# Two 64-row low-rank matmuls issued as a pair in place of two 128-row ones half full of zeros

## The diff under test

The zeros are gone. `low_st` now holds the weights of an even chunk in rows 0 to 63 and those of the odd chunk after it in rows 64 to 127. The queue of SyncE copies the 64 rows of `z_st` by a DMA from partitions 64 to 127 into partitions 0 to 63 for each tile. `hidden` of an even chunk issues its four ternary matmuls, then two low-rank matmuls with 64 rows each: one on rows 0 to 63 that ends the even chunk's bank, one on rows 64 to 127 that starts the odd chunk's bank. `hidden` of the odd chunk then has only its four ternary matmuls. The pair waits for the read of both banks. In the preparation one set of four transposes and one copy by ScalarE fall away.

```diff
-        low_st = sb("low_st", [P, HID], F32R)
+        low_st = sb("low_st", [P, H // 2, P], F32R)
...
+            def z_copy(i, k):
+                sp.wait_ge(zl_done, at(i, 1, 1))
+                sp.dma_start(z_st[0:PR, k % 2, :].bitcast(F32), z_st[PR:P, k % 2, :].bitcast(F32)
+                             ).then_inc(z_copied[k % 2], 16)
+
+            z_copy(0, 0)
+
             def tile_steps(i, k):
+                if not is_tile(i, NT - 1):
+                    z_copy(i + 1, k + 1)
...
-            pool.memset(low_rep[:, :, 0:PR], 0.0).then_inc(zeros_ready, 1)
-            pool.memset(z_st[0:PR, :, :].bitcast(F32), 0.0).then_inc(zeros_ready, 1)
...
             def hidden(i, k, h):
-                pe.wait_ge(r_done, at(i, H, h - 1))
-                if h == 0:
-                    pe.wait_ge(zl_done, at(i, 1, 1))
-                dst = p_bank[h % 2][:, :]
+                odd = h % 2
+                if not odd:
+                    pe.wait_ge(r_done, at(i, H, h - 1))
                 cols = slice(h * P, (h + 1) * P)
                 for kd in range(KD):
                     for m in (xT_h, xT_l):
-                        pe.matmul(dst, tern1[:, kd, cols], m[:, k % 2, kd, :], start=(kd == 0 and m is xT_h), stop=False)
-                pe.matmul(dst, low_st[:, cols], z_st[:, k % 2, :], start=False, stop=True).then_inc(p_ready, 1)
+                        ins = pe.matmul(p_bank[odd][:, :], tern1[:, kd, cols], m[:, k % 2, kd, :],
+                                        start=(not odd and kd == 0 and m is xT_h),
+                                        stop=(odd == 1 and kd == KD - 1 and m is xT_l))
+                if odd:
+                    ins.then_inc(p_ready, 1)
+                    return
+                if h == 0:
+                    pe.wait_ge(zl_done, at(i, 1, 1))
+                    pe.wait_ge(z_copied[k % 2], ring_dma(i, k % 2, 2))
+                pe.wait_ge(r_done, at(i, H, h))
+                pe.matmul(p_bank[0][:, :], low_st[0:PR, h // 2, :], z_st[0:PR, k % 2, :],
+                          start=False, stop=True).then_inc(p_ready, 1)
+                pe.matmul(p_bank[1][:, :], low_st[PR:P, h // 2, :], z_st[PR:P, k % 2, :], start=True, stop=False)
```

More of the change, by code:

```diff
@@ L134, in build @@
         low_hr = sb("low_hr", [P, H, R], F32R)
-        low_rep = sb("low_rep", [P, H, P])
+        low_rep = sb("low_rep", [P, H // 2, P])
         xbuf = sb("xbuf", [P, UNROLL, CH, D])
@@ L181, in build @@
         ident_ready = sem("ident_ready")
-        zeros_ready = sem("zeros_ready")
         abs1_done = sem("abs1_done")
@@ L218, in build @@
         zl_done = sem("zl_done")
+        z_copied = [sem(f"z_copied{n}") for n in range(2)]
         decay_ready = sem("decay_ready")
@@ L238, in build @@
         added = sem("added")
-        prep_banks = [bank[n] for n in (0, 1, 2, 3, 7, 0, 0, 1, 2, 3, 7, 1, 2, 3, 2, 3, 2, 3)]
+        prep_banks = [bank[n] for n in (0, 1, 2, 3, 7, 0, 0, 1, 2, 3, 7, 2, 3, 2, 3, 2, 3)]
         readers = ["act",
@@ L247, in build @@
                    "act", "act", "act", "act",
-                   "act", "act",
+                   "act",
                    "act",
@@ L252, in build @@
         V_STEP, WT_STEP, U_STEP, WTB_STEP, LOW_STEP, T1_STEP, LST_STEP, WFT_STEP, T2_STEP, WF_STEP = (
-            0, 1, 2, 4, 5, 6, 10, 12, 13, 17)
+            0, 1, 2, 4, 5, 6, 10, 11, 12, 16)
         def prep_bank(step):
@@ L497, in _ @@
                 act.activation(tern1[:, n // 2, (n % 2) * TOK:(n % 2 + 1) * TOK], b[:, :], ACT.Copy).then_inc(prep_act, 1)
-            for n in range(2):
-                b = written(LST_STEP + n)
-                act.activation(low_st[:, n * TOK:(n + 1) * TOK], b[:, :], ACT.Copy).then_inc(prep_act, 1)
+            b = written(LST_STEP)
+            act.activation(low_st[:, :, :], b[:, :].rearrange("p (a b) -> p a b", a=H // 2), ACT.Copy).then_inc(prep_act, 1)
             decay_low(0)
@@ L696, in _ @@
             dve.wait_ge(low_h_done, 1)
-            dve.wait_ge(zeros_ready, 1)
+            pairs = low_rep[:, :, :].rearrange("p a (two c) -> p (a two) c", two=2)
             for n in range(4):
-                cols = slice(PR + n * R, PR + (n + 1) * R)
+                cols = slice(n * R, (n + 1) * R)
                 if n % 2 == 0:
-                    ins = dve.tensor_copy(low_rep[:, :, cols], low_hr[:, :, :])
+                    ins = dve.tensor_copy(pairs[:, :, cols], low_hr[:, :, :])
                 else:
-                    ins = dve.tensor_tensor(low_rep[:, :, cols], low_nat[:, :, :], low_hr[:, :, :], ALU.subtract)
+                    ins = dve.tensor_tensor(pairs[:, :, cols], low_nat[:, :, :], low_hr[:, :, :], ALU.subtract)
             ins.then_inc(low_ready, 1)
@@ L900, in _ @@
             pe.wait_ge(low_ready, 1)
[L901 to L905, removed]
+            b = claim(LST_STEP)
+            for m in range(4):
+                ins = pe.transpose(b[:, m * P:(m + 1) * P], low_rep[:, m, :], ident[:, :])
+            ins.then_inc(prep_pe, 1)
             decay_product(0)
-            wait_read(pe, LST_STEP + 1)
-            pe.wait_ge(zeros_ready, 2)
+            wait_read(pe, LST_STEP)
             def second_layer_weights():
```

## What the kernel has to compute

```python
def _bitlinear(x, w_latent):
    scale = clip(mean(abs(w_latent), axis=1, keepdims=True), 1e-05, None)
    tern = clip(round(w_latent / scale), -1.0, 1.0)
    return x @ (tern * scale).T

xn = _layernorm(x)                                   # x: 16 x 1024 x 256
h = _bitlinear(xn, w_fc) + gate * (xn @ v.T @ fast_b.T @ u.T)   # 1024 hidden, rank 16
r = maximum(h, 0.0)
out = x + attn(xn) + _bitlinear(r * r, w_proj)       # attn: gated scan with 64 channels
```

## Baseline

| | before |
|---|---|
| time, median of three runs | 838.36 us |
| span of the profiled execution | 835.3 us |
| TensorE matmul busy | 809.6 us, 97% |
| VectorE busy | 647.6 us, 78% |
| ScalarE busy | 506.7 us, 61% |
| chain that ended last | TensorE 94% |
| low-rank matmuls (L822) | 256, mean 390 ns |

### One profiled run, no edit

The page is one execution under the profiler, slowest core; times in us unless marked ns, Lnnn a source line. Parts: engine busy times, 40 slices in busy tenths (PEclk is TensorE's granted clock), DMA queues, the critical chain, the costliest instruction groups (busy, mean ns, idle before and its releaser), DMA issues.

```text
span 835.3 us, 13538 instructions
## 1 busy us (share of the span) xinstructions
PE 809.6 (97%) x3794; PEld 665.7 (80%) x3794; DVE 647.6 (78%) x1196; ACT 506.7 (61%) x843; POOL 222.8 (27%) x753
## 2 busy tenths in 40 slices
PE   2889999999999999999999999999999999999997
PEld 2778888888888888888888888888888888888875
DVE  4768887778887777888777888777788877788764
ACT  3666665566666566666556666656666655666663
POOL 4342213333222333221333322233322133332100
PEclk9999999999999999999999999999999999999999
DMA  8000111110111110111111011111011111101001
GB/s 265 5 0 1 52 51 50 52 34 18 51 51 50 50 50 7 43 50 50 50 50 34 17 50 50 50 50 50 10 40 50 50 50 50 36 15 51 26 25 51
DMA packets 37946, 37.36 MB, mean 45 GB/s; under 512 B 2704, under 2 KB 37280, under 8 KB 37920
## 3 DMA queue, kind: packets, MB, share of 16 engines
q1 hardware_dynamic: 36000, 36.51, 13.5%
q10 hardware_dynamic: 1920, 0.54, 0.3%
HBM read 20.27 MB, written 16.78 MB: 44 GB/s over the span
## 4 chain that ended last, share of the span: by engine, by line
PE 94%; issue 2%; POOL 2%; DVE 1%; ACT 1%; DMA 0%; DVEq 0%; ACTq 0%; POOLq 0%
PE bank L828 27%; PE bank L821 27%; PE bank L761 21%; PE bank L822 7%; PE bank L774 4%; PE bank L842 3%; PE bank L803 1%; PE bank L804 1%; PE bank L794 1%; PE bank L793 1%; PE bank L892 0%; DVE xn L573 0%; POOL newton L361 0%; POOL newton L360 0%; PE bank L857 0%
## 5 line engine op out<-in xcount | busy, mean ns | idle before, releaser
L445 ACT ACTIVATE r_buf<-bank,s 128x512 f32<-128x512 f32 x256 | 176.5, 689 | 284.6 <-PE bank L822 283.0
L616 DVE CAST q_h<-q_buf 128x512 fp32r<-128x512 f32 x256 | 110.3, 431 | 152.0 <-ACT q_buf L451 150.3
L618 DVE TENSOR_TENSOR q_l<-q_buf,q_h 128x512 fp32r<-128x512 f32 x256 | 205.5, 803 | 8.8
L828 PE MATMUL bank<-q_h,tern 128*128 128x512 f32 x512 | 205.2, 401 | 0.8 <-DVE q_l L618 0.8
L821 PE MATMUL bank<-xT_h,tern 128*128 128x512 f32 x512 | 199.6, 390 | 0.3 <-ACT low_st L500 0.3
L828 PE MATMUL bank<-q_l,tern 128*128 128x512 f32 x512 | 199.8, 390 | 0.0
L821 PE MATMUL bank<-xT_l,tern 128*128 128x512 f32 x512 | 199.4, 389 | 0.0
L374 POOL TENSOR_TENSOR fg_l<-fg,fg_h 128x512 fp32r<-128x512 f32 x32 | 48.6, 1520 | 489.5 <-ACT fg_h L425 489.5
L451 ACT ACTIVATE q_buf<-r_buf 128x512 f32<-128x512 f32 x256 | 161.6, 631 | 10.9
L821 PEld LDWEIGHTS bank<-xT_h,tern 128*128 128x128 f32 x512 | 96.1, 188 | 21.3 <-ACT low_st L500 0.8
L821 PEld LDWEIGHTS bank<-xT_l,tern 128*128 128x128 f32 x512 | 96.1, 188 | 20.3
(11 more groups left out here) (138 smaller groups left out, 1144.1 us busy)
## 6 DMA issues: line engine op xcount, KB each, us to landing
xbuf<-L_attn_x SPq DMA_DIRECT2D x32, 512.0 KB, 4.3
out<-obuf SPq DMA_DIRECT2D x31, 512.0 KB, 3.0
wfc_nat<-L_ffn_w_fc SPq DMA_DIRECT2D x1, 1024.0 KB, 12.4
wpj_nat<-L_ffn_w_proj SPq DMA_DIRECT2D x1, 1024.0 KB, 9.5
wu_nat<-L_attn_W_U SPq DMA_DIRECT2D x1, 512.0 KB, 9.1
out<-obuf SPq DMA_DIRECT2D x2, 256.0 KB, 2.1
wv_all<-L_attn_W_V ACTq DMA_DIRECT2D x1, 256.0 KB, 5.6
wtop_nat<-L_attn_W_toP ACTq DMA_DIRECT2D x1, 128.0 KB, 6.9
```

The source lines that it names most:

```text
L445: act.activation(r_buf[:, h % 2, :], p_bank[h % 2][:, :], ACT.Relu, scale=s1[:, h:h + 1]).then_inc(r_done, 1)
L616: dve.tensor_copy(q_h[:, h % QR, :], q_buf[:, h % QR, :]).then_inc(qh_done, 1)
L618: dve.tensor_tensor(q_l[:, h % QR, :], q_buf[:, h % QR, :], q_h[:, h % QR, :], ALU.subtract).then_inc(ql_done, 1)
L828: ins = pe.matmul(y_bank[g][:, :], tern2[:, h, g * P:(g + 1) * P], m[:, h % QR, :], start=False, stop=(h == H - 1 and m is q_l))
```

## Timing with the edit

New time over old: 1.0192, so slower.

The kernel after took 854.03 us (median of four runs, 851.54 to 854.05) against 838.41 us for the kernel before on the same chip (837.58 to 838.65): a ratio of 1.0192, with a 95% interval of 1.0168 to 1.0216. The change costs 15.6 us, 1.9%.

The account below looks back on a forecast made before the run. The prediction took TensorE's issue order to bound the kernel. Each of 128 pairs was to take 1.09 us where 0.91 us stood, 0.18 us more, so 23 us on the path and 862 us, range 811 to 884.

Parts of the forecast that it names:

- The path: TensorE's issue order, 0.23 us per matmul: Whole kernel: TensorE's matmuls carry 94% of the chain; each costs the 0.23 us between starts, not its 0.39 us record.
- The array empties at a change of row shape: Into the pair: the array seems to empty first, about 0.32 us from the last 128-row matmul instead of 0.23.
- 0.32, then 0.43, then 0.34 us around a pair, 1.09 us in all: Last 128-row matmul to second one behind the pair: 0.32 + (0.50 - 0.07) + 0.34 = 1.09 us, against 0.91 before.
- The two halves overlap: The two 64-row matmuls of a pair run side by side; with free shape changes, 128 x 0.23 = 29 us saved.
- 128 x 0.18 = 23 us on the path, so 862 us: All 128 pairs: each takes 0.18 us more than the four distances before, 23 us on the path, so 862 us.
- no wait stands between the matmuls: TensorE's chain: ternary matmuls at 94% and low-rank ones at 7% follow each other with no wait between them.
- The copy and the second bank's ReLU are off the path: At the pair: z_st's copy is asked for half a tile early; the ReLU has a projection and four matmuls to finish in.
- The preparation loses a copy of 0.54 us, and the first pair may wait a microsecond or two for the DMA: Preparation and first pair: one 0.54 us copy falls away, while a DMA wait of a microsecond or two may come; small.
- The strongest way to the other side, 810 us with free changes of shape: At the pairs: 128 to 64 rows needs no emptying, full-pace overlap, near 810 us; chance of faster 0.31.
- The second other way, 838 us with neither overlap nor emptying: At the pairs: halves neither overlap nor empty the array, time stays at 838 us; chance of the same 0.09.

## Afterwards

### Why the prediction was right, and what its sum missed

The main cause of the loss of 15.6 us is the change of row shape. Twice per pair TensorE empties before it takes up matmuls of the other row count: the matmul behind such a change starts 0.32 us after the one ahead of it instead of 0.227. The first weight load behind each change, which elsewhere runs under the matmul ahead, runs in the open and adds 0.11 us to the next distance. Two changes make some 0.41 us per visit to the 64-row shape, against 0.227 us that one pair saves, so 0.18 us are lost on most of the 128 pairs. With the same order, waits and copy but all 128 rows the kernel took 836.61 us, against 837.86 us for the kernel before on that chip; with the 64-row matmuls not paired, so 256 visits, it took 938.15 us.

- *The path: TensorE's issue order, 0.23 us per matmul.* Right. TensorE is busy for 97% of the span before and after, and the distances between its starts account for most of the change: 0.50 us of the 0.58 us by which a tile grew.
- *The array empties at a change of row shape.* Right, though it was forecast from a single change, from 128 to 16 rows, in the preparation, where the matmuls stood 0.42 us apart. The weight load began 0.07 us before the modelled end of the matmul ahead there, and the same 0.07 us stands at the pair (400.67 against 400.74). A load that was only late, for want of its data, did not wait so long: in the kernel before, the one with cc_h began 0.14 us ahead of that end (435.46 against 435.60). This is what the Trainium skill states in "TensorEngine Tiling (Array Packing)", section Key Properties: "Changing tiling mode (not just tile) drains the TensorE". The runs agree: 0.32 us in place of 0.23, at every visit.
- *0.32, then 0.43, then 0.34 us around a pair, 1.09 us in all.* Right; the timeline has 0.32, 0.43 and 0.34 us.
- *The two halves overlap.* Right. They start within 0.01 us, and with the second matmul of each pair left out the kernel still took 852.54 us. The Trainium skill, "TensorE: Matmul & The Clock Gate", section The mechanism, says that matmuls on distinct groups of rows overlap; the trace agrees, with both starts at 400.67.
- *128 x 0.18 = 23 us on the path, so 862 us.* Too large by 7 to 8 us: the kernel after took 854.03 us. Two parts were left out. A quarter of the pairs stand ahead of transposes, which were never at the full pace behind a matmul: their eight take 0.79 us before and 0.85 us after, so the open load costs 0.055 us there and not 0.11, which is 2 us over 32 tiles. And the statement that no wait stands between the matmuls was wrong: TensorE's load unit waited 10.1 us for the scan's s_st ahead of the product with cc_h. That wait was slack for a slower tile; it shrank to 0.4 us in all, and the distances ahead of and behind the product with cc_h, 0.292 and 0.337 us before, became 0.238 and 0.234 us, 0.16 us less per tile. That is 5 us. When the pairs had all 128 rows the wait was back at 10.1 us, so it was the longer tile that took it up and not the new order. Together the sum becomes 16 us against the measured 15.6 us. That it comes so close is in part chance: the sum accounts for 0.50 us of the 0.58 us by which a tile grew. The 0.08 us left out are 2.6 us in 32 tiles, and small gains elsewhere, such as 0.8 us less before tile 1 in the profiled execution, stand against them.
- *The copy and the second bank's ReLU are off the path.* Right; with both kept and all 128 rows, nothing was lost (836.61 us).
- *The preparation loses a copy of 0.54 us, and the first pair may wait a microsecond or two for the DMA.* Neither shows in the time. The first pair starts 0.33 us after the matmul before it, like all others. The first matmul of `hidden` comes 1.47 us earlier than before (35.05 against 36.52). The first transposes of the second layer's weights, though, wait for VectorE's signs in both kernels (0.77 us before, 1.10 us after) and come only 0.79 us earlier (39.53 against 40.32). The profiled execution already had 0.77 us of that at the first transposes of x, ahead of all that was changed, so the time of the copy is lost again there.
- *The strongest way to the other side, 810 us with free changes of shape.* The overlap that it needs exists; the free changes do not. The range began at 811 us, just above the 809 to 810 us of this way, though a faster kernel was given a chance of 0.31.
- *The second other way, 838 us with neither overlap nor emptying.* Both halves of it are wrong: the pair overlaps, and each change costs.

### What to carry to other kernels

Half-empty rows are worth filling only where the matmuls of the smaller row count stand together. Here a visit costs 0.41 us and each pair in it saves 0.227 us, so a visit with one pair loses, and by these distances two pairs of useful work in one visit would about break even. That is worked out: with each pair issued twice a visit takes 0.32 + 0.34 + 0.32 + 0.34 = 1.32 us, where the six distances of four 128-row matmuls take 1.36 us; no run had two useful pairs in a visit. The rows of zeros cost nothing here: with 512 columns, a 128-row matmul half full of zeros took its 0.227 us like any other. And before adding up what a longer path costs, look for the engine's small waits: one wait that cost 0.16 us per tile, invisible at 97% busy, gave back 5 us of what the pairs cost.

### What the runs showed of the hardware

- A change between 128-row and 64-row matmuls costs about 0.2 us each way: 0.09 us for emptying (0.32 against 0.227) and 0.11 us for a weight load in the open. With 256 visits, each for one 64-row matmul, a tile took 27.90 us in place of 24.67 us: 0.40 us per visit.
- Two 64-row matmuls on the two halves of the rows, writing two banks, start within 0.01 us and take the distance of one; the second adds at most 0.02 us (a tile of 25.25 us with it, 25.17 us without). A further pair in the same visit costs 0.21 to 0.22 us.
- A record of 0.50 us is the mark of a weight load that nothing hid: it stands on the first matmul behind a change of shape or a late operand, for 64 and for 128 rows, and the next start is then 0.11 us later (0.34 us in place of 0.227, or 0.43 us in place of 0.32 where the shape changes again).
